# The order of one slot on TensorE: transposes behind the scores, attend behind the first half of the values, projection ahead of the last two products

### What does this kernel compute?

```python
def layer(x, Wqkv, bqkv, Wproj, bproj, adj):          # x: (128, 64, 512) float32
    b, n, e = x.shape; h, dh = 16, 32
    qkv = (x @ Wqkv + bqkv).reshape(b, n, 3, h, dh)
    q, k, v = jnp.transpose(qkv, (2, 0, 3, 1, 4))
    mask = adj + jnp.eye(n, dtype=adj.dtype) > 0
    scores = jnp.einsum('bhnd,bhmd->bhnm', q, k) / jnp.sqrt(dh)
    scores = jnp.where(mask[None, None], scores, jnp.finfo(scores.dtype).min)
    y = jnp.einsum('bhnm,bhmd->bhnd', jax.nn.softmax(scores, axis=-1), v)
    return jnp.transpose(y, (0, 2, 1, 3)).reshape(b, n, e) @ Wproj + bproj

x = layernorm(x + layer(x, L0...))
x = layernorm(x + layer(x, L1...))
```

### What does the change do?

In a slot with seven products TensorE's order was scores, A11, A12, S3, S2, first half of the values, transposes, S1, second half of the values, attend, S4, A22, projection. It becomes scores, transposes, A11, A12, S3, S2, first half of the values, attend, S1, second half of the values, projection, S4, A22. The transposes write the accumulator's banks 1 and 2 instead of two banks of `att`, and so wait until the difference and the values that stood there are saved; S3 waits for the copy of the transposed probabilities. The wait for the scores' masking moves from the transposes to attend. ScalarE copies the transposed probabilities first in its slot. VectorE adds the residual ahead of the last difference, and its statistics behind it. The slots of plain products are reordered in the same sense.

```diff
+def in_midst(k, p):
+    return k < LAST and not plain(k + 1) and len(v_tiles(k, p)[0]) > 0
+
+TILES_AHEAD = [PAIRS]
+for _slot in range(ALL_PAIRS):
+    TILES_AHEAD.append(TILES_AHEAD[-1] + sum(len(_tiles) for _tiles in v_tiles(_slot // PAIRS, _slot % PAIRS)))
...
         def turned_banks(k):
-            return acc[:, 0:2, :] if drained(k) else att[:, 2:4, :]
+            return acc[:, 0:2, :] if drained(k) else acc[:, 1:3, :]
...
             def transpose_probs(pair, k):
                 pe.wait_ge(probs_done, pair + 1)
                 if not drained(k):
-                    pe.wait_ge(masked_done, pair + 2)
+                    rounds = pair + 1 + PAIRS
+                    pe.wait_ge(diff_done, 2 * chained(rounds))
+                    pe.wait_ge(plain_saved, 2 * plain_rounds(rounds))
+                    pe.wait_ge(v_saved, TILES_AHEAD[pair + 1])
...
             def attend(pair, k):
                 pe.wait_ge(v_saved, pair + 1)
                 pe.wait_ge(probsT_saved, pair + 1).then_inc(attend_begun, 1)
+                if not drained(k):
+                    pe.wait_ge(masked_done, pair + 2)
...
             # TensorE, slot(k, p)
                 scores(k, p)
+                if pair > 0:
+                    transpose_probs(pair - 1, k)
...
                 elif plain(k + 1):
                     plain_product(r, 0, 0)
+                    if pair > 0:
+                        pe.wait_ge(probsT_saved, pair)
                     plain_product(r, 0, 1)
+                    plain_product(r, 1, 0)
                     if within:
-                        plain_product(r, 1, 0)
-                        if pair > 0:
-                            transpose_probs(pair - 1, k)
                         values(group + within[0], 0)
-                        if pair > 0:
-                            attend(pair - 1, k)
-                        plain_product(r, 1, 1)
+                    if pair > 0:
+                        attend(pair - 1, k)
+                    plain_product(r, 1, 1)
+                    if within:
                         values(group + within[0], 1)
...
-                elif within:
-                    for e in (A11, A12, S3, S2):
-                        product(r, e)
-                    values(group + within[0], 0)
-                    transpose_probs(pair - 1, k)
...
-                    product(r, S1)
-                    values(group + within[0], 1)
-                    attend(pair - 1, k)
-                    product(r, S4)
-                    product(r, A22)
...
-                if pair > 0:
+                else:
+                    for e in (A11, A12):
+                        product(r, e)
+                    pe.wait_ge(probsT_saved, pair)
+                    for e in (S3, S2):
+                        product(r, e)
+                    if within:
+                        values(group + within[0], 0)
...
+                        attend(pair - 1, k)
+                        product(r, S1)
+                        values(group + within[0], 1)
+                        project(pair - 1)
+                    else:
+                        attend(pair - 1, k)
+                        product(r, S1)
+                    product(r, S4)
+                    product(r, A22)
+                if pair > 0 and not in_midst(k, p):
                     project(pair - 1)
...
             # ScalarE, slot(k, p): ahead of the slot's first save_chain
+                if pair > 0:
+                    save_probsT(pair - 1, k)
...
-                if pair > 0:
-                    save_probsT(pair - 1, k)
+                if not drained(k):
+                    exponentials(pair)
+                if in_midst(k, p):
+                    split_y(pair - 1, k)
                 if seven:
                     save_chain(r, 2)
-                if not drained(k):
-                    exponentials(pair)
...
             # VectorE, slot(k, p): the late weight splits move ahead of shift_scores
+                in_front = divmod(pair - 1, PAIRS)
+                if in_front in LATE and in_front not in LOW_AT_ONCE:
+                    split_pair(*LATE[in_front])
                 shift_scores(pair)
...
                 normalise_probs(pair)
+                if in_midst(k, p):
+                    residual(pair - 1)
                 if seven:
                     add_diff(r, 0)
+                if in_midst(k, p):
+                    residual_stats(pair - 1)
```

More of the change, by code:

```diff
@@ L751, in slot @@
-                        plain_product(r, 1, 1)
+                    if pair > 0:
+                        attend(pair - 1, k)
+                    plain_product(r, 1, 1)
+                    if within:
                         values(group + within[0], 1)
-                    else:
[L754 to L757, removed]
+                else:
[6 more added lines that the diff above has]
+                        values(group + within[0], 0)
+                        if (k, p) == MIX_SLOT:
+                            pe.wait_ge(side_done, chained(r) + 1)
+                            mix_bias(1, acc[:, 3, :])
+                        attend(pair - 1, k)
+                        product(r, S1)
+                        values(group + within[0], 1)
+                        project(pair - 1)
+                    else:
@@ L758, in slot @@
                         attend(pair - 1, k)
-                        plain_product(r, 1, 1, (1,))
-                elif within:
-                    for e in (A11, A12, S3, S2):
-                        product(r, e)
-                    values(group + within[0], 0)
[L764 to L768, removed]
-                    product(r, S1)
-                    values(group + within[0], 1)
-                    attend(pair - 1, k)
+                        product(r, S1)
@@ L1131, in residual, with residual_stats @@
                                         ALU.add).then_inc(residual_done, 1)
+            def residual_stats(pair):
+                q = pair % 4
                 dve.wait_ge(residual_done, pair + 1)
@@ L1225, in slot @@
                     normalise(pair - 2)
-                in_front = divmod(pair - 1, PAIRS)
-                if in_front in LATE and in_front not in LOW_AT_ONCE:
-                    split_pair(*LATE[in_front])
                 if in_front == LAST_PLAIN[0]:
@@ L1267, in _ @@
             residual(ALL_PAIRS - 1)
+            residual_stats(ALL_PAIRS - 1)
             normalise(ALL_PAIRS - 1)
```

### What did one profiled run look like?

The page is one execution under the profiler, slowest core; times in us unless marked ns, Lnnn a source line. Parts: engine busy times, 40 slices in busy tenths (PEclk is TensorE's granted clock), DMA queues, the critical chain, the costliest instruction groups (busy, mean ns, idle before and its releaser), DMA issues.

```text
span 1784.3 us, 58491 instructions
## 1 busy us (share of the span) xinstructions
PE 1760.6 (99%) x25664; PEld 1503.3 (84%) x25664; DVE 1478.8 (83%) x1973; ACT 889.0 (50%) x1689; POOL 822.2 (46%) x768
## 2 busy tenths in 40 slices
PE   9999999999999999999999999999999999999997
PEld 8788888888888888888778788888888888888885
DVE  5788988888888888888868988888888888888887
ACT  5455544554554455545445455555455544544533
POOL 1455544545544555542325454554445554445511
PEclk9999999999999999999999999999999999999999
DMA  9123222222212222123323122212222212222111
GB/s 220 42 61 90 61 61 67 64 70 61 51 53 67 61 73 61 42 62 91 96 72 96 50 61 73 61 44 60 67 61 67 62 37 66 71 63 61 43 49 43
DMA packets 124524, 118.63 MB, mean 66 GB/s; under 512 B 8816, under 2 KB 88688, under 8 KB 124272
## 3 DMA queue, kind: packets, MB, share of 16 engines
q1 hardware_dynamic: 123632, 113.85, 25.8%
q10 hardware_dynamic: 640, 1.05, 0.3%
HBM read 81.31 MB, written 33.55 MB: 64 GB/s over the span
## 4 chain that ended last, share of the span: by engine, by line
PE 93%; DVE 4%; issue 1%; ACT 1%; POOL 0%; POOLq 0%; DVEq 0%
PE acc L559 32%; PE acc L615 18%; PE acc L701 13%; PE acc L706 7%; PE att L660 6%; PE att L647 6%; PE att L677 5%; PE acc L588 5%; DVE wqk_lo L1059 1%; PE att L615 1%; PE acc L718 1%; DVE row_max L1102 0%; ACT probsT L928 0%; DVE probs L1096 0%; DVE x_res L1130 0%
## 5 line engine op out<-in xcount | busy, mean ns | idle before, releaser
L559 PE MATMUL acc<-x_hi,wqk_hi 128*128 128x256 f32 x1568 | 473.9, 302 | 6.3 <-DVE qk L1089 5.5
L559 PE MATMUL acc<-x_lo,wqk_hi 128*128 128x256 f32 x1568 | 443.1, 283 | 0.0
L559 PE MATMUL acc<-x_hi,wqk_lo 128*128 128x256 f32 x1568 | 441.2, 281 | 0.0
L1297 POOL TENSOR_TENSOR var_eps<-mean_var,epsilon 128x1 f32<-128x1 f32 x128 | 24.2, 189 | 844.2 <-DVE mean_var L1136 844.2
L909 ACT ACTIVATE partial<-acc,bias_qkv 128x256 f32<-128x256 f32 x336 | 159.0, 473 | 493.4 <-PE acc L559 493.4
L559 PEld LDWEIGHTS acc<-x_hi,wqk_hi 128*128 128x128 f32 x1568 | 296.2, 189 | 25.4 <-DVE wqk_lo L1059 6.1
L559 PEld LDWEIGHTS acc<-x_lo,wqk_hi 128*128 128x128 f32 x1568 | 295.1, 188 | 0.2 <-issue 0.2
L559 PEld LDWEIGHTS acc<-x_hi,wqk_lo 128*128 128x128 f32 x1568 | 295.1, 188 | 0.0
L928 ACT ACTIVATE probsT<-att 128x1024 f32<-128x1024 f32 x123 | 126.5, 1029 | 220.4 <-PE att L660 220.4
L1104 DVE TENSOR_TENSOR probs<-probs,row_max 128x1024 f32<-128x1024 f32 x128 | 206.1, 1610 | 4.4
L1110 DVE TENSOR_REDUCE row_sum<-probs 128x16 f32<-128x1024 f32 x128 | 156.0, 1219 | 61.7 <-ACT probs L934 61.4
(11 more groups left out here) (105 smaller groups left out, 3349.2 us busy)
## 6 DMA issues: line engine op xcount, KB each, us to landing
x_res<-in_x SPq DMA_DIRECT2D x64, 256.0 KB, 2.9
hidden<-x_res SPq DMA_DIRECT2D x64, 256.0 KB, 2.1
x_in<-hidden SPq DMA_DIRECT2D x64, 256.0 KB, 5.1
x_res<-hidden SPq DMA_DIRECT2D x64, 256.0 KB, 2.7
out<-x_res SPq DMA_DIRECT2D x64, 256.0 KB, 2.1
x_in<-in_x SPq DMA_DIRECT2D x60, 256.0 KB, 5.4
w_raw<-in_L_gnn_Wqkv SPq DMA_DIRECT2D x96, 64.0 KB, 2.1
w_raw<-in_L_gnn_Wqkv SPq DMA_DIRECT2D x16, 128.0 KB, 6.3
```

The costliest lines, as they stand in the source:

```text
L559: last = nc.tensor.matmul(bank, w[:, e, kk, P * j:P * (j + 1)], xs[:, e, kk, :], start=(e in (A11, A12, S3) and kk == 0 and i == 0), stop= ...
```

### What were the times without the change?

| measure | before |
|---|---|
| time, median of 3 runs (lowest to highest) | 1785.18 us (1784.33 to 1786.08) |
| profiled execution: time, span | 1786.05 us, 1784.3 us |
| granted TensorE clock, mean | 0.996 |
| TensorE (PE) busy | 1760.6 us, 99% |
| VectorE (DVE) busy | 1478.8 us, 83% |
| ScalarE (ACT) busy | 889.0 us, 50% |
| GpSimd (POOL) busy | 822.2 us, 46% |
| chain that ended last | PE 93%, DVE 4%, issue 1%, ACT 1% |
| mean of one product matmul (line 559) | 302, 283, 281 ns for its three kinds |
| one slot of seven products (scores at 806.91 to scores at 820.41) | 13.50 us |

### What was expected?

TensorE was taken to bound the kernel, busy 99% of the span. From 1785 us, minus 5 for switches, plus 41 for the values, 27 for first slots and 2 for the low part and probabilities, gave 1850 us, range 1825 to 1872.

### What happened to the run time?

Slower: a run takes 6.5% more time than it did.

The changed kernel took 1901.53 us (median of 4 runs, 1899.67 to 1901.57) where the kernel before took 1784.76 us beside it: a ratio of 1.0653, 95% interval 1.0637 to 1.0669. That is 117 us slower; the forecast was 65 us slower, and its range ended at 1872 us.

The account below looks back on a forecast made before the run.

Parts of the forecast that it names:

- The direction: Whole kernel: slower with chance 0.90, within 0.2% 0.03, faster 0.07.
- the named waits: On TensorE: transposes wait for the saved values, 41 us; a stage's first slots also for the last difference, 27 us.
- ScalarE's save of the values: Ahead of the transposes: copies end too late behind the save of S4, 0.5 us in some 81 slots, 41 us.
- wait 0.55 us for the last difference: In 27 first slots of a stage: scores stall 0.55 us, part of about 1.0 us each, 27 us.
- 2 us for the low part of the attended rows: At the projection: low part comes with almost no slack; 2 us, including transposes in plain slots waiting for probabilities.
- The gain from cheaper switches: Behind the scores: transposes replace the slow first product, gaining 0.05 us a slot, about 5 us in 109 slots.

### Why was the prediction wrong on the size?

**The main cause of the outcome is the place of the projection.** In the changed kernel the 2.8 us of the projection no longer stand between the last two products (S4, A22) and the next scores and transposes, and several saves that these need come too late. With the projection and its residual alone put back at the end of the slot, and every other part of the change kept, the kernel took 1775.5 us instead of 1901.5. The changed kernel takes 117 us more than the one before, so without the early projection nothing of the loss is left, and the rest of the change is 10 us faster than the kernel before (1785.9 us beside that run). The largest wait, 54.0 us of the transposes for the values' bank, needs both the early projection and the transposes' new place and bank. What an early projection costs in the old order was not run, so it isn't shown that it costs as much by itself.

**What the early projection costs, piece by piece.** Each figure is the time saved by one edit, in the order in which they were put on top of each other, with the projection left early. The pieces depend on each other: saving the values first gave 52 us alone and 66 us behind the edit in the first row, since 14 us had gone into the wait for the low part.

| edit | time, us | less, us |
|---|---|---|
| the changed kernel | 1901.5 | |
| VectorE splits off the low part of the attended rows ahead of the sum | 1878.6 | 23.0 |
| and ScalarE saves the values ahead of S4 | 1812.5 | 66.1 |
| and VectorE's late weight splits stand behind the shift of the scores | 1796.3 | 16.2 |
| for comparison: the changed kernel with the projection at the end of the slot | 1775.5 | 20.8 |

The last 20.8 us contain the wait of a stage's first scores for the last difference: 17.1 us in 28 waits, or 28 times 0.68 us, 19 us, by the starts of the instructions. The comparison kernel does not have the other edits, so what lies beyond those 19 us is not taken apart further.

**The direction and the named waits: right.** The prediction had the transposes wait 0.5 us in a regular slot for ScalarE's save of the values, and 0.4 us in a stage's first slot, 52 us together. The profile has 54.0 us in 109 waits, 0.52 and 0.38 us each. It had the first scores of a stage wait 0.55 us for the last difference, 15 us together. The profile has 17.1 us. Both were worked out from the starts on TensorE, ScalarE and VectorE in the kernel before, and the sum of the two, 67 us, is nearly all that was forecast. By the distances between starts they are somewhat larger: the transposes come 0.60 us later in a regular slot and 0.44 us in a stage's first, and the first scores 0.68 us.

**The step that failed: 2 us for the low part of the attended rows.** The second part of the projection needs this low part. The prediction said that it comes with almost no slack, and counted 2 us for it together with waits of the transposes for their probabilities (0.5 us in the profile). The slack had been seen and was priced as if almost none were enough. Before the change the low part was ready 1.77 us ahead of its reader:

```profile
816.98 0.63 DVE L1121 TENSOR_TENSOR yT_lo<-att,yT_hi 128x512 fp32r<-128x512 f32 x1
...
819.38 1.10 PE L706 MATMUL acc<-wvp_hi,yT_lo 128*128 128x512 f32 x4
```

In the changed kernel it is ready 0.10 us ahead in the first two slots of a stage, which still cost 0.05 us each, and it is late in the other two, which lose 0.3 us each. Splitting off the low part ahead of the sum of the probabilities gave 23 us instead of the 2 that were counted. In the kernel where ScalarE already saved the values first, the same edit was worth 37 us (1849.5 to 1812.5). By the rows, the reason is that the low part stands behind a chain of five steps: save of S1 on ScalarE, the difference, the sum of the probabilities, its reciprocal, and the split on VectorE. In two of four slots ScalarE reaches the first of these late, because the exponentials and the high part stand ahead of it, in the last slot also three casts. Before the change the projection came later and hid all of that.

**A wait left out of the sum.** In a stage's first slot S3 waits for the copy of the transposed probabilities, since ScalarE still has the values' copies and three casts of the next group in front of that copy. The products between transposes and values take 3.37 us there instead of 2.95: 0.42 us in 27 slots, 11 us. The profile records only 4.3 us of it as idle time. It went away when the values were saved ahead of S4.

**A second step left out.** The late weight splits of VectorE (low parts of weights, `wqk_lo`), moved ahead of the shift of the scores, delay the masking, and attend now depends on the masking. That affects few slots, but there attend waited up to 2.5 us and both parts of the projection behind it. Put back, they gave 16 us. This too shows only beside the early projection: with the projection at the end and the splits still ahead of the shift, attend didn't wait for the masking at all. The four splits of such a slot took 1.4 us there and 5.6 us in the changed kernel. Three of the four, in the changed kernel and then with the projection at the end:

```profile
1075.15 4.35 DVE L1076 TENSOR_TENSOR wqk_lo<-w_raw,wqk_hi 128x256 fp32r<-128x256 f32 x3
```

```profile
1002.89 1.09 DVE L1082 TENSOR_TENSOR wqk_lo<-w_raw,wqk_hi 128x256 fp32r<-128x256 f32 x3
```

In the first, GpSimd ran its operations of 128x512 at the same time, one behind the other from 1073.65 to 1080.63. In the second it started the first of them at 1003.69, as VectorE's splits were nearly done. There VectorE transposes the input ahead of the statistics that GpSimd waits for; in the changed kernel it does so between these statistics and the splits. Which order on VectorE is to blame was not tested by itself.

**The gain from cheaper switches: right in kind and size, and outweighed.** The prediction took 0.05 us a slot. With the projection at the end, a slot takes 13.46 us against 13.50 before, 0.04 us. That is some 4 of the 10 us that this kernel gains; the other part wasn't forecast and lies in two slots with late weight splits (15.79 to 13.65 us and 19.13 to 14.05). The transposes start 0.84 us behind the scores as products did, and they take 0.85 us instead of 0.79, but the slow first product behind the scores is saved. The Trainium skill, "TensorEngine Tiling (Array Packing)", section "Key Properties", says that changing the tiling mode drains TensorE. This trace agrees that a change of tile shape costs time: the first product behind the scores, which use tiles of 32 by 64, takes 0.39 us against a mean of 0.28 to 0.30. But the first transposes behind them cost only about 0.06 us more.

**The range.** Its upper end, 1872 us, left 22 us for what had not been priced. Beside the table, the forecast is short by 21 us for the low part (2 counted, 23 measured), 14 for the values (52 and 66, of which 11 are the wait of S3), 16 for the late splits (none counted), and 6 for the last difference and what remains with it (15 and 20.8). Against that the rest of the change gained 10 us instead of 5. Together that is 52 us, and 51.5 lie between 1850 and 1901.5.

### What carries over to other kernels?

A block of independent work on the busiest engine is also time in which other engines save what stands behind it. Before moving such a block, list every save that it covers, with its start and end beside the new start of its reader, and price each one whose margin comes out near zero as late (0.10 us was not enough here); here the margins were given away for nothing, as the moved block itself became no cheaper. Look at the order on the saving engine first: ScalarE waited 4.47 us for one product, for 3.8 us of them with finished values behind it, and saving the values ahead of that product was worth 52 to 66 us. After removing one wait, measure again, since 14 of 66 us went straight into the next one.

### What did the runs show of the hardware?

The wait of a pipelined matmul can be nearly invisible as idle time. Splitting off the low part of the attended rows earlier gave 23 us, while the PE rows of the changed kernel recorded 4.7 us of waits for it. The weight loads' rows recorded 43.6 us in 110 waits, which is too much in turn, as it is nearly twice what came back. Neither number is the cost. The distances between starts are: in a stage's last slot 0.43 us instead of 0.23 ahead of the waiting matmuls and 1.04 instead of 0.93 behind their start.

VectorE's subtraction of the maxima takes 1.22 us when it starts with GpSimd idle, and about 1.0 us more when GpSimd is already at work. The two cases in the changed kernel, and GpSimd's rows beside the first:

```profile
1254.24 2.23 DVE L1121 TENSOR_TENSOR probs<-probs,row_max 128x1024 f32<-128x1024 f32 x1
...
1267.35 1.22 DVE L1121 TENSOR_TENSOR probs<-probs,row_max 128x1024 f32<-128x1024 f32 x1
```

```profile
1254.11 1.28 POOL L1356 TENSOR_TENSOR x_in<-xT,x_in 128x512 f32<-128x512 f32 x1
1255.35 2.27 POOL L1356 TENSOR_TENSOR x_in<-xT 128x512 f32<-128x512 f32 x1
```

GpSimd's first operation runs at its usual 1.28 us while VectorE's is stretched. Then GpSimd's next one is stretched to 2.27 us, and its first 1.12 us lie beside VectorE's, which ends at 1256.47. They look as if they took turns rather than shared. VectorE's search for the maxima just ahead (1252.99, 1.22 us), which has one input, ran beside GpSimd's work unstretched. The Trainium skill, "GPSIMD Engine Reference", section "Specifications", lists GpSimd's memory interfaces as shared with VectorE, with contention for VectorE instructions that have two inputs in SBUF, the on-chip memory that these operands lie in. The subtraction has two such inputs, and this trace agrees. This delay is one of the things in front of the exponentials in the third slot of a stage; it was not tested by itself how much of the late low part it causes.
